# Norm of x split into fp16 pairs and turned by transposing transfers; weight pieces one step later

**Profile.** How to read it: one execution, slowest core, us unless ns; L and a number is a source line. 1 busy time by engine, 2 the same in 40 slices (tenths; PEclk the granted TensorE clock), 3 DMA queues, 4 the chain that set the end, 5 groups by cost and what they waited for, 6 DMA issues and landing times.

```text
span 1485.3 us, 43970 instructions
## 1 busy us (share of the span) xinstructions
PE 1338.4 (90%) x15551; PEld 1103.8 (74%) x15551; DVE 1037.3 (70%) x2252; ACT 927.6 (62%) x1686; POOL 729.2 (49%) x744
## 2 busy tenths in 40 slices
PE   4788988888888899739699999999999999999996
PEld 2566767676677677622488888888888888888885
DVE  5678888888888888979565666665665656666663
ACT  3477777777777776629455565555565555655553
POOL 5455445555545554300165555555555555555553
PEclk9799999999999999955699999999999999999998
DMA  5345555555555555475145544444445544444443
GB/s 171 95 118 132 136 133 144 140 143 134 138 138 141 139 137 129 123 241 247 41 81 76 80 80 78 80 76 77 77 82 76 81 75 81 78 78 78 79 78 40
DMA packets 311458, 161.59 MB, mean 109 GB/s; under 512 B 229504, under 2 KB 290080, under 8 KB 310240
## 3 DMA queue, kind: packets, MB, share of 16 engines
q1 hardware_dynamic: 284000, 120.47, 31.7%
q0 software_dynamic: 27264, 38.41, 16.8%
HBM read 72.28 MB, written 53.23 MB: 85 GB/s over the span
## 4 chain that ended last, share of the span: by engine, by line
PE 49%; DMA 1%; issue 0%; DVE 0%; SPq 0%; ACT 0%; POOL 0%; POOLq 0%
PE pe_h L1365 25%; PE pe_y L1379 25%; DMA xe_T<-xe_hl 1%; SPq L1263 0%; DMA rows_in<-xn_rows,idx_st 0%; DVE xe_hl L1421 0%; POOL out_rows L1293 0%; DVE sq_sb L1427 0%; ACT r_sb L1337 0%; DVE h_hl L1430 0%; ACT xe_hl L1316 0%; ACT y_sb L1327 0%; POOL rows_in L1283 0%; DVE idx_st L1409 0%; SPq L1259 0%
## 5 line engine op out<-in xcount | busy, mean ns | idle before, releaser
L1365 PE MATMUL pe_h<-xe_T,we_sb 128*128 128x256 f16 x3408 | 420.0, 273 | 13.9 <-DMA xe_T<-xe_hl 13.8
L1379 PE MATMUL pe_y<-we_sb,h_hl 128*128 x3408 | 418.1, 273 | 0.0
L1427 DVE TENSOR_TENSOR sq_sb<-r_sb 128x512 f32<-128x512 f32 x284 | 196.0, 690 | 271.2 <-ACT r_sb L1337 271.2
L1365 PEld LDWEIGHTS pe_h<-xe_T,we_sb 128*128 x3408 | 334.0, 98 | 54.8 <-issue 15.3
L1379 PEld LDWEIGHTS pe_y<-we_sb,h_hl 128*128 128x128 f16 x3408 | 333.5, 98 | 38.6
L1283 POOL DMA_INDIRECT rows_in<-xn_rows,idx_st x142 | 160.2, 1128 | 369.9 <-DVE idx_st L1409 338.7
L1337 ACT ACTIVATE r_sb<-pe_h 128x512 f32<-128x512 f32 x284 | 167.9, 591 | 186.6 <-PE pe_h L1365 186.5
L1293 POOL DMA_INDIRECT out_rows<-y_sb,idx_st x142 | 249.6, 1758 | 56.9 <-issue 42.4
L1430 DVE TENSOR_TENSOR h_hl<-sq_sb,h_hl 128x512 f16<-128x512 f32 x284 | 196.6, 692 | 11.5 <-DVE sq_sb L1427 0.6
L1341 ACT ACTIVATE h_hl<-r_sb 128x512 f16<-128x512 f32 x284 | 179.0, 630 | 9.1
L403 POOL TENSOR_TENSOR wp_s<-wp_raw,wp_s 128x512 f16<-128x512 f32 x64 | 74.0, 1156 | 148.2 <-ACT wp_s L523 148.2
(11 more groups left out here) (160 smaller groups left out, 1927.7 us busy)
## 6 DMA issues: line engine op xcount, KB each, us to landing
wp_raw<-in_w SPq DMA_DIRECT2D x64, 256.0 KB, 4.9
w_split<-wp_s SPq DMA_DIRECT2D x64, 256.0 KB, 4.7
we_sb<-w_split SPq DMA_DIRECT2D x8, 2048.0 KB, 14.7
xg<-in_x SPq DMA_DIRECT2D x16, 512.0 KB, 4.7
cg<-in_ctxT SPq DMA_DIRECT2D x16, 512.0 KB, 5.4
qd<-q_hl SPq DMA_DIRECT2D x128, 64.0 KB, 3.6
out_rows<-x SPq DMA_DIRECT2D x64, 128.0 KB, 4.3
xn_rows<-xn SPq DMA_DIRECT2D x64, 128.0 KB, 3.3
```

What stands on the lines that cost most here:

```text
L1365: i = pe.matmul(ps_h[:, c % 2, half * MT:(half + 1) * MT], weights(v, w, ci * F + f * P, P), xT[:, b, a, ci], start=(ci == 0 and w == 0 an ...
L1379: i = pe.matmul(ps_y[:, b, s, 0:D], h_hl[:, c % HR, a, half * MT + s * P:half * MT + (s + 1) * P], weights(v, w, at, D), start=(c == 0 and ...
L1427: dve.tensor_tensor(sq_sb[:, c % 2], r_sb[:, c % 2], r_sb[:, c % 2], ALU.mult).then_inc(sq_done, 1)
```

**Timings so far.**

| | us |
|---|---|
| median of 3 runs | 1483.26 (1480.74 to 1483.93) |
| the profiled execution | 1487.37 |
| its span | 1485.3 |
| busy in the span: TensorE, VectorE, ScalarE, GpSimd | 1338.4, 1037.3, 927.6, 729.2 |
| of them from 60 to 540 us (attention) | 426.07, 397.08, 349.06, 245.47 |
| share of DMA engine time from 60 to 540 us | 0.53 |
| TensorE's granted clock, from 60 to 540 us | 0.94 |

**Computes.**

```
h = layernorm(x)                                   # 64 x 128 tokens of 256
Q, K, V = h @ Wq.T + bq, ctx @ Wk.T + bk, ctx @ Wv.T + bv   # 16 heads of 16
scores over a causal window of 16 tokens, softmax, weighted sum of V
x = x + tanh(g_xattn) * (attention @ Wo.T + bo)
h = layernorm(x)
logits = h @ w_g.T; two best of 8 experts; capacity cut
y_e = square(relu(h_e @ c_fc[e])) @ c_proj[e]
x = x + tanh(g_ffn) * sum(prob * y_e)
```

**Modification.** The normed x (xn) is no longer turned by TensorE. ScalarE rounds it to fp16 and GpSimd subtracts, both on xn itself and into a new tile x_hl; four transposing transfers per group, issued from the SyncE queue, then write the turned pair xT_hl, from which Q is projected as before. So part 0 and its use of ps_g are gone from TensorE and ScalarE, and `full` is kept for V alone. For this the norm of a group of x is begun two steps sooner (one for the second group), with all four batches in one step. The weight pieces are split one step later than before (piece r - 1 in step r), and in ScalarE's order before the second norm and the exponential instead of at the end of the step.

```diff
...
@@ -228,6 +229,10 @@
         def at(r, lag):
 
             return [4 * g for g in range(1, NGROUP) if first(g) + lag == r]
+
+        def ahead(r, lag):
+
+            return [4 * g for g in range(2, NGROUP) if first(g) - (2 if g > 2 else 1) + lag == r]
 
         def before_scores(r, lag):
 
@@ -281,6 +286,16 @@
                     sp.wait_ge(done, gcnt(k, r))
                     sp.dma_start(vw[QB:P, g, 0, part], vw[0:P - QB, g, 1, part]).then_inc(v_shift[g], 16)
 
+            def turn_x(k, r):
+
+                sp.wait_ge(x_hi, gcnt(k, r))
+                sp.wait_ge(x_lo, gcnt(k, r))
+                if r >= 4:
+                    sp.wait_ge(q_ps, gcnt(k, r - 4))
+                for b in range(GB):
+                    sp.dma_start_transpose(xT_hl[:, :, :, b * P:(b + 1) * P].rearrange("p h c n -> p (h c) n"),
+                                           x_hl[:, b].rearrange("p h d -> p (h d)")).then_inc(xT_in, 16)
+
             def heads_of_q(k, r):
 
                 g = (r // 4) % 2
@@ -310,11 +325,13 @@
                     sp.wait_ge(c_lo, gcnt(k, r))
                     sp.dma_start(cg[:, g], c_g[nxt]).then_inc(c_in[g], 16)
 
+            turn_x(0, 0)
             load_c(0, 0)
             sp.wait_ge(qd_zero, 2)
             heads_of_q(0, 0)
             sp.wait_ge(init_dve, 3)
             shift_v(0, 0)
+            turn_x(0, 4)
             load_x(0, 0)
 
             def step(k, r):
@@ -333,12 +350,14 @@
                     load_x(k, base)
                 for base in at(r, 2):
                     load_c(k, base)
-                if valid(k, r, 1):
-                    b = (r - 1) % 2
-                    sp.wait_ge(wp_done, cnt(k, r - 1))
-                    sp.dma_start(piece_of(k, r - 1)[1], wp_s[:, b]).then_inc(wp_out[b], 16)
-                    if valid(k, r, -1):
-                        sp.dma_start(wp_raw[:, b], piece_of(k, r + 1)[0]).then_inc(wp_in[b], 16)
+                if valid(k, r, 2):
+                    b = r % 2
+                    sp.wait_ge(wp_done, cnt(k, r - 2))
+                    sp.dma_start(piece_of(k, r - 2)[1], wp_s[:, b]).then_inc(wp_out[b], 16)
+                    if valid(k, r, 0):
+                        sp.dma_start(wp_raw[:, b], piece_of(k, r)[0]).then_inc(wp_in[b], 16)
+                for base in ahead(r, 1):
+                    turn_x(k, base)
 
             schedule(sp, step)
             for b in range(2):
...
@@ -372,15 +392,19 @@
                 pool.wait_ge(x_in[g], 16 * (k + r // 8 + 1))
                 pool.tensor_tensor(xb[:, g], xg[:, g], gbo[:, :].unsqueeze(1).to_broadcast([P, GB, D]), ALU.add).then_inc(xb_done, 1)
 
-            def low_part(k, r, part):
+            def low_x(k, r):
+
+                pool.wait_ge(x_hi, gcnt(k, r))
+                if r >= 4:
+                    pool.wait_ge(xT_in, 64 * gcnt(k, r - 4))
+                pool.tensor_tensor(x_hl[:, :, 1], xn[:, :, :], x_hl[:, :, 0], ALU.subtract).then_inc(x_lo, 1)
+
+            def low_v(k, r):
 
                 g = (r // 4) % 2
-                pool.wait_ge(full_done, gcnt(k, r, 2) - (1 if part == 0 else 0))
-                if part == 0:
-                    pool.tensor_tensor(xT_hl[:, 1], full[:, :, :], xT_hl[:, 0], ALU.subtract).then_inc(xT_lo, 1)
-                if part == 3:
-                    pool.tensor_tensor(vw[:, g, 1, 1], full[:, :, :].rearrange("p a (b d) -> p (a b) d", d=D), vw[:, g, 1, 0],
-                                       ALU.subtract).then_inc(v_lo, 1)
+                pool.wait_ge(full_done, gcnt(k, r))
+                pool.tensor_tensor(vw[:, g, 1, 1], full[:, :, :].rearrange("p a (b d) -> p (a b) d", d=D), vw[:, g, 1, 0],
+                                   ALU.subtract).then_inc(v_lo, 1)
 
             def rstd_in(k, r):
                 pool.wait_ge(dve_ln, gcnt(k, r, 2))
@@ -403,21 +427,21 @@
                 pool.tensor_tensor(wp_s[:, b, 1], wp_raw[:, b], wp_s[:, b, 0], ALU.subtract).then_inc(wp_done, 1)
 
             rstd_in(0, 0)
+            split_c(0, 0)
+            low_x(0, 0)
             pool.memset(qd[:, 1], 0.0).then_inc(qd_zero, 1)
-            split_c(0, 0)
-            low_part(0, 0, 0)
             rstd_in(0, 4)
             pool.wait_ge(init_act, 2)
             pool.tensor_scalar(gx_s[:, :], gtanh[:, 0:1], 1.0 / WA, None, ALU.mult)
-            low_part(0, 0, 3)
+            low_v(0, 0)
+            low_x(0, 4)
             pool.wait_ge(bias_sum, 1)
             pool.tensor_scalar(gbo[:, :], gbo[:, :], gtanh[:, 0:1], None, ALU.mult).then_inc(init_pool, 1)
             pool.wait_ge(init_pool, 3)
             add_xb(0, 0)
-            low_part(0, 4, 0)
 
             def step(k, r):
-                for base in at(r, -1):
+                for base in ahead(r, 0):
                     rstd_in(k, base)
                 if valid(k, r, 2):
                     pool.wait_ge(st2_done, cnt(k, r - 2, 2))
@@ -430,14 +454,14 @@
                     pool.tensor_tensor(mr2[:, :], mv2[:, 0:1], rstd2[:, :], ALU.mult).then_inc(mr2_done, 1)
                     pool.wait_ge(mr2_done, cnt(k, r - 2))
                     pool.tensor_tensor(shift2[:, :], zrow[:, 0:1], mr2[:, :], ALU.subtract).then_inc(shift2_done, 1)
+                for base in ahead(r, 1):
+                    low_x(k, base)
                 for base in at(r, 3):
-                    low_part(k, base, 3)
-                for base in at(r, 0):
-                    low_part(k, base, 0)
+                    low_v(k, base)
                 for base in at(r, 1):
                     split_c(k, base)
-                if valid(k, r, 0):
-                    low_piece(k, r)
+                if valid(k, r, 1):
+                    low_piece(k, r - 1)
                 for base in before_scores(r, 4):
 
                     if r >= 1:
@@ -456,20 +480,15 @@
                     act.wait_ge(v_ps, gcnt(k, r - 4))
                 act.activation(c_hl[:, 0], cg[:, g], ACT.Copy).then_inc(c_hi, 1)
 
-            def keep_full(k, r, part):
-
-                if part > 0:
-                    act.wait_ge(xT_lo, gcnt(k, r))
-                elif not isint(k) or r >= 4:
-                    act.wait_ge(v_lo, gcnt(k, r - 4))
-                act.activation(full[:, :, :], ps_g[:, :, :], ACT.Copy).then_inc(full_done, 1)
+            def high_x(k, r):
+
+                act.wait_ge(xn_done, gcnt(k, r))
+                if r >= 4:
+                    act.wait_ge(xT_in, 64 * gcnt(k, r - 4))
+                act.activation(x_hl[:, :, 0], xn[:, :, :], ACT.Copy).then_inc(x_hi, 1)
 
             def prep(k, r, part):
                 g = (r // 4) % 2
-                if part == 0:
-                    act.wait_ge(xT_ps, gcnt(k, r))
-                    act.activation(xT_hl[:, 0], ps_g[:, :, :], ACT.Copy).then_inc(xT_hi, 1)
-                    keep_full(k, r, 0)
                 if part == 1:
                     act.wait_ge(q_ps, gcnt(k, r))
                     if r >= 4:
@@ -486,14 +505,16 @@
                 if part == 3:
                     act.wait_ge(v_ps, gcnt(k, r))
                     act.activation(vw[:, g, 1, 0], ps_g[:, :, :].rearrange("p a (b d) -> p (a b) d", d=D), ACT.Copy).then_inc(v_hi, 1)
-                    keep_full(k, r, 3)
+                    if r >= 4:
+                        act.wait_ge(v_lo, gcnt(k, r - 4))
+                    act.activation(full[:, :, :], ps_g[:, :, :], ACT.Copy).then_inc(full_done, 1)
 
             def norm_out(k, r, batches):
 
                 g = (r // 4) % 2
                 act.wait_ge(shift_done, gcnt(k, r))
                 if not isint(k) or r >= 4:
-                    act.wait_ge(xT_ps, gcnt(k, r - 4))
+                    act.wait_ge(x_lo, gcnt(k, r - 4))
                 for b in batches:
                     i = act.activation(xn[:, b], xg[:, g, b], ACT.Identity, bias=shift[:, b:b + 1], scale=rstd[:, b:b + 1])
                 if GB - 1 in batches:
...
@@ -534,8 +555,8 @@
             prep(0, 0, 1)
             prep(0, 0, 3)
             norm_out(0, 4, range(GB))
+            high_x(0, 4)
             weights(0, 0)
-            prep(0, 4, 0)
             weights(0, 1)
 
             def step(k, r):
@@ -552,11 +573,10 @@
                 if valid(k, r, 3):
                     act.wait_ge(x2T_ps, cnt(k, r - 3))
                     act.activation(x2T[:, :, :], ps_m[:, D:2 * D].rearrange("p (c n) -> p c n", c=DC), ACT.Copy).then_inc(x2T_done, 1)
-                for base in at(r, -1):
-                    norm_out(k, base, (0, 1))
-                if not at(r, 3):
-                    for base in at(r, 0):
-                        prep(k, base, 0)
+                if valid(k, r, 1):
+                    high_piece(k, r - 1)
+                for base in ahead(r, 1):
+                    high_x(k, base)
                 if valid(k, r, 2):
                     norm2(k, r - 2)
                 for base in at(r, 1):
@@ -566,13 +586,8 @@
                 for part in (3, 2, 1):
                     for base in at(r, part):
```

(42 more changed lines are left out.)

**Estimate beforehand.** The prediction took attention steps as bound by turn-taking of TensorE and VectorE, with ScalarE between. Counting 2.9 us per group, 41 us gained, less about 5 us at the start, it forecast 1447 us, range 1424 to 1470.

**Effect.** The edit cost 10.0% of the run time.

The changed kernel took 1632.18 us (median of 4 runs, 1629.65 to 1635.24) against 1483.6 us for the kernel before (1480.74 to 1488.87): 1.0998 times as long, 95% interval 1.0961 to 1.1034. It is slower by 148.6 us.

What follows compares the result with a forecast made beforehand.

Steps and rivals of the forecast that it cites:

- Uses a piece a step after its transfer was asked for: Attention part, weight pieces: the change uses a piece one step after its transfer was asked for; no separate size given.
- The transposing step would become a plain one: Attention part, 14 groups: step falls from 11.3 to 6.8 us, 4.5 us per group, 63 in all; 2.9 counted, 41 us.
- That GpSimd would keep this step late: Same step: GpSimd's low halves of x and V beside the residual sum delay the next norm's shift and ScalarE; unsized separately.
- The statistics in one step: Whole input norm's statistics sit in the step making q's low half; a reason to count 2.9 of 4.5 us, unsized separately.
- The start, about 5 us: First group's path: four transposing transfers, some 1.3 us of issue each, replace TensorE's transposes; about 5 us lost.
- The other side (1497 us): Four transposes per group hold the transfer queue 5.1 us before the stores; 13 us lost, 1497 us; slower by over 0.2%: 0.10.

Runs made afterwards that it cites:

- the fastest run: The kernel before with only the change's weight-piece handling, the piece's store and load at the head of the queue's step, x turned by TensorE: 1435.35 us, ratio 0.9658.

**Why the prediction was wrong.**

**The main cause.** Forecast were 1447 us, some 36 us less than before; measured were 1632.2 us. The kernel became 148.6 us slower because the change put the split of a weight piece ahead of the second norm on ScalarE, while the piece's load is issued behind that norm's store in the one queue of transfers. The engines then go around in a ring: norm, its store, (transfers of qd, V or x), the next load, its landing, the split, the next norm. ScalarE's wait for a piece rose from 19.1 us to 142.5 us (60 to 540 us in both). A group of four steps lasts 47.5 us instead of 37.4 (means of nine and ten groups of the traces), all of it in the two steps that meet a late load: 15.5 us instead of 10.9, and 14.4 us instead of 8.65. With the transposing transfers made plain, which alone kept the time (1630.7 us), moving the load and store of a piece to the head of the queue's step brought 1454.9 us; moving the split back to the end of ScalarE's step brought 1519.3 us. The kernel before with only the weight pieces handled as in the change took 1600.6 us, and 1435.4 us with the load at the head. So the ring is shown by cutting it at two places.

**"Uses a piece a step after its transfer was asked for."** The prediction took this for a gain of the change, and it is the step that failed worst. It holds for both kernels: before, step r issues the load of piece r + 1 and splits it in step r + 1; after, step r issues the load of piece r and splits it in step r + 1. The index moved on both sides. What did change is the place within the step: from the end of ScalarE's order to its middle, ahead of the norm for which the queue waits. By the order of the code, in the kernel before the split stood behind the second norm of its step, and a round of the ring took two steps; in the changed kernel it stands ahead of that norm, and a round takes one. The prediction has no term for this wait.

**The transposing step would become a plain one (4.5 us for each of 14 groups).** The prediction took a step of 11.3 us, in which TensorE transposes x's norm, and a step of 6.8 us without preparation, and counted 2.9 of the 4.5 us between them as gain. The step of 11.3 us was rightly seen as late, with ScalarE's wait for a piece, 1.55 us, and TensorE's idle 2.80 us in it, but it was put down to the transposes as well. In the changed kernel the step without transposes lasted 16.2 us (338.64 to 354.79 us). With the new turning alone and the pieces as before, it lasted 11.7 us. With the transposes kept and the load at the head it lasted 7.45 us, and without them 6.8 us. Of the 4.5 us, 0.65 (7.45 - 6.8) go with the transposes and 3.85 (11.3 - 7.45) with the late load. The gain per group that was forecast (2.9 us) was there to be had, but by an early load: 1435.4 us, without the new turning. That GpSimd would keep this step late did not show: it came to the full 6.8 us.

**The statistics in one step.** The prediction held back part of the gain because all four statistics of a group's norm now stand in the step with q's low half. That this would cost something was right: with the load at the head this step lasts 9.7 us, and 8.65 us where they are spread (316.63 to 325.28), 1.05 us more. In the last group, which has no statistics of a next group, the same step takes 8.4 us in both kernels. The 1.05 us alone are more than the 0.65 us saved by the transposes.

**The start, about 5 us.** The prediction gave back about 5 us at the start, and this was right. The first transposition of the weights begins at 53.7 us instead of 48.1 us, 5.6 us later.

**The other side (1497 us).** The prediction's strongest way to a loss was that the four transposing transfers hold the queue for 5.1 us in each group, 13 us lost in all. The queue was rightly named, but not what makes it dear. Where x is turned by transfers the kernel is slower by 31.5 us alone (1517.6 against 1486.1 us), by 30.1 us on top of the moved pieces (1630.7 against 1600.6 us), and by 19.6 us where the load goes first (1454.9 against 1435.35 us).

Of the 31.5 us, 5.9 are the start. In ten groups from 144 to 535 us a group then lasts 39.1 us instead of 37.4: 1.05 us more in the step with all four statistics, and 0.7 us more in the one that lost the transposes. Its load of a piece is late because the second norm, for whose store the queue waits, begins 1.9 us later behind these statistics. After the turning transfers the queue waits for a norm again in each of these groups, so their time does not show on the path there. This is read from the traces; no run put the statistics back.

Of the 19.6 us, some 4.6 are the start, 2.9 the next two groups, and 9.7 the eleven groups behind them (34.2 against 33.3 us in the mean). Here ScalarE still waits 34.8 us for pieces, against 0.9 us: about half of its waits are for loads that are issued right behind the turning transfers, the others for loads behind the qd transfers.

**A transfer that turns is not slow for others.** That transposing transfers disturb the others is out: loads of a piece landed in 4.4 us with them and with plain ones. The Trainium skill (Advanced Engine Details and Errata, section X-Bar Transpose (TRN2)) states that transposing DMAs on trn2 are as fast as regular ones; for the time of the whole kernel the runs agree (1632.2 against 1630.7 us). Their issue is another matter, and there the runs differ: 1.27 us against 0.61 us for a plain transfer of the same tile in the expert part.

The Trainium skill (DMA: Bandwidth & Descriptors, section Rules for kernel authors) advises to issue a DMA early, compute, and wait on it late. The runs agree, with the addition that early is a place in a queue: the same load, a few lines sooner in the same step, is worth 165 to 176 us here.

**What to carry to other kernels.**

When work moves to another step or another place in an engine's order, write down for its input which instruction issues the load, what the issuing queue waits for ahead of that, and whether the engine that waits for the landing is the one that releases the queue: a ring can cost its full round in each step; here it did so in two steps of four. A lag that grows on both the issuing and the using side gains no time. Before a long step is credited to the work in it, look at whether the wait in it has another releaser; here an earlier load took away 3.85 of the 4.5 us, and the removal of the work 0.65.

**What the runs showed of the hardware.**

Issuing a transposing transfer of a 128 x 512 fp16 tile held the queue for 1.27 us (median), a plain one of the same tile 0.61 us; the former landed 3.4 us after its issue.

TensorE paid for a wait a second time, behind it. In the kernel after, the granted clock from 322 to 327 us was 0.50, the lower of the two levels (1.2 of 2.4 GHz), after waits of 2.62 and 1.80 us; the twelve matmuls of K took 5.28 us there (321.97). In the fastest run, without such waits, they took 2.75 us at a granted clock of 1.00. From 60 to 540 us the granted clock was 0.94 before and 0.84 after. So in these stretches a late transfer cost its wait and then a few microseconds of work at half the rate: in the kernel before too, the 2.80 us of waiting for pT were followed by 0.50 from 328.2 to 332.6 us.
